# Mamba stage: half of the state readout moved to TensorE by block-diagonal matrices of B

## The chip, the core and the metric

One NeuronCore of a Trainium2 chip runs the whole program. Its engines are TensorE (PE, with its weight loads shown apart as PEld), VectorE (DVE), ScalarE (ACT), GpSimd (POOL) and SyncE (SP), which issues transfers. Each has its own instruction queue and works through it in order; they meet at semaphores. The metric is the device time of one execution in microseconds, lower is better. The kernel before: 1312.22 us, the median of 3 runs (1309.91 to 1312.49).

## What is computed

Four layers are applied to x of 32 sequences x 256 steps x 128 channels, each with a layer norm in front and a residual sum behind: linear attention, an FFN, a Mamba layer, the same FFN again. Only the Mamba layer (D_INNER 256, 16 states for each inner channel) is touched:

```python
B_ssm = (xc @ W_xproj)[..., D_STATE:]
delta = jax.nn.softplus(xc @ W_dt + b_dt)
A = -jnp.exp(A_log)
deltaA = jnp.exp(delta[..., None] * A)
dx = delta * xc
def step(s, t):
    dA_t, dx_t, B_t, x_t = t
    s = dA_t * s + dx_t[:, :, None] * B_t[:, None, :]
    y = jnp.einsum('bdn,bn->bd', s, B_t) + Dp * x_t
    return (s, y)
...
y = jnp.transpose(ys, (1, 0, 2)) * jax.nn.silu(z)
return y @ W_out
```

Here `xc` is the silu of a causal convolution of 4 taps over x @ W_in, and the readout is the einsum over the 16 states n.

## The kernel before

x stays in SBUF for the whole program. A unit is 2 sequences, 512 tokens (UC); there are 16 units (NU). In the Mamba stage the 256 inner channels are two halves h of 128 partitions, and tokens lie along the free dimension. The 16 states of one half are taken two at a time (GS = 2), so a unit has NI = 16 passes k: h = k // 8, states 2(k % 8) and 2(k % 8) + 1. A pass on 128 x 1024 elements goes through four engines:

- ACT, `exps` (L1149): the decay exp(delta * A), two instructions of 128 x 512 into PSUM; two slots of 1024 (ND = 2), so a pass's decay can be written only when the scan two passes back is done.
- DVE or POOL, `drive`: dx * B into a slot of `states` (8 slots). POOL does passes 0, 4, 7, 8, 15 (L864), DVE the other 11 (L913).
- DVE, `scan` (L923): the recurrence, in place, one instruction of 1024 elements.
- POOL, `read` (L870): states * B, in place, all 16 passes.
- PE, `reduce` (L970): adds each 512-column state to `ps_y` by a product with the identity. One such float32 product is two PE instructions in the trace, each with its own weight load.

Every engine's order is written out by hand, as a loop over k with the rest of the unit's work hung in at fixed k. On ACT: at k = 2 `silu` of unit u+1 (two table loads and three activations, L1106 to L1117), at 6 and 8 `softplus_dt`, at 9 `scalar_normalise` (L158), at 11 to 13 copies of turned x and of z, at 5 and 14 `copy_dx` (L1140), which puts dx into PSUM for DVE's drives. On DVE: `take_y` (L931), which gates `ps_y`, at k = 11 for the first half and at k = 3 of the next unit for the second; `take_delta` (L905) at 7 and 9; `add_out` (L936) at 10. On PE: `reduce` runs two passes behind (LAG = 2); convolution, B, dt, z and output products stand between. SP spreads B over all partitions (`b_all`) by four broadcast transfers for each unit. Two first and two last units are written out, the other 12 are a hardware loop of 4 units in each round.

## Time and profile before

| | us |
|---|---|
| median of 3 runs | 1312.22 |
| the profiled execution | 1311.65 |
| its span, first to last instruction | 1309.9 |
| busy PE, PEld | 1121.7, 592.4 |
| busy DVE, ACT, POOL | 1178.5, 772.7, 1151.3 |
| granted TensorE clock, mean | 0.955 of full |

Attention fills the span up to about 265 us, the first FFN up to about 333 us, the Mamba stage runs to 1239 us, the second FFN to the end. In a row of a timeline the columns are start, duration, engine, line, operation, output<-inputs, shape and count; a bracket at the end gives the idle time of the engine before it and what ended it. In a row of groups the pair behind the bar is busy time and mean duration of one, and behind the next bar stands idle time. Instructions of one engine that follow each other without a wait overlap a little, so the step from one start to the next is shorter than the duration shown.

### The profile page before, as it was taken

What the parts mean: (1) busy time and instruction counts of PE and PEld (TensorE: products, weight loads), DVE (VectorE), ACT (ScalarE), POOL (GpSimd) and SP (SyncE); (2) the same over time, 40 slices, a digit from 0 to 9 for tenths busy, and PEclk for the clock granted to TensorE, in tenths of its full rate; (3) what the DMA queues carried; (4) which work ended last, traced back from release to release, by engine and by line L of the source; (5) the groups of instructions that cost most, each with busy time, mean ns of one, the idle gap of its engine ahead of it and who ended that gap; (6) DMA issues with size and microseconds to landing.
All of it is one profiled execution on the core that took longest, in us unless ns stands there. A gap on an engine that the chain in (4) does not pass through costs nothing. (4 is left out here: it accounts for less than half of the span.)

```text
span 1309.9 us, 14848 instructions
## 1 busy us (share of the span) xinstructions
PE 1121.7 (86%) x3680; PEld 592.4 (45%) x3680; DVE 1178.5 (90%) x1467; ACT 772.7 (59%) x1365; POOL 1151.3 (88%) x819
## 2 busy tenths in 40 slices
PE   5899999779688898988889889888888988987688
PEld 3676666657233343343333334334333333432366
DVE  4999999879289999999999999999999999899788
ACT  3544444377575756757566575765756657554295
POOL 5888878688189999999999999999999999999796
PEclk9999999979889998989989999998998999989989
DMA  5000000000040303113031130311303113030002
GB/s 179 1 1 0 0 0 0 1 1 2 33 188 39 129 0 130 77 54 130 1 129 77 54 129 0 129 69 62 130 0 129 74 56 129 1 129 0 1 33 97
DMA packets 14816, 78.37 MB, mean 60 GB/s; under 512 B 2848, under 2 KB 3616, under 8 KB 6432
## 3 DMA queue, kind: packets, MB, share of 16 engines
q1 hardware_dynamic: 14752, 77.70, 14.9%
q14 instruction: 47, 0.39, 0.1%
q8 instruction: 17, 0.28, 0.1%
HBM read 72.98 MB, written 4.72 MB: 59 GB/s over the span
## 5 line engine op out<-in xcount | busy, mean ns | idle before, releaser
L870 POOL TENSOR_TENSOR mamba_states<-mamba_states,mamba_b_all 128x1024 f32<-128x1024 f32 x256 | 597.9, 2362 | 31.8 <-DVE mamba_states L923 31.8
L923 DVE TENSOR_TENSOR_SCAN mamba_states<-mamba_decay,mamba_states 128x1024 f32<-128x1024 f32 x256 | 577.2, 2275 | 17.9 <-ACT mamba_decay L1149 17.9
L970 PE MATMUL mamba_ps_y<-mamba_states,ident 128*128 128x512 f32 x1024 | 498.6, 617 | 40.4 <-POOL mamba_states L870 40.3
L1149 ACT ACTIVATE mamba_decay<-mamba_delta,mamba_a_neg 128x510 f32<-128x510 f32 x512 | 331.1, 680 | 201.8 <-DVE mamba_states L923 199.4
L970 PEld LDWEIGHTS mamba_ps_y<-mamba_states,ident 128*128 128x128 f32 x1024 | 193.4, 196 | 304.9 <-issue 213.5
L913 DVE TENSOR_TENSOR mamba_states<-mamba_ps_dx,mamba_b_all 128x1024 f32<-128x1024 f32 x176 | 211.8, 1204 | 11.3 <-ACT mamba_ps_dx L1140 10.9
L864 POOL TENSOR_TENSOR mamba_states<-mamba_dx,mamba_b_all 128x1024 f32<-128x1024 f32 x80 | 188.9, 2361 | 0.2
L625 PE MATMUL att_ps_sum<-att_kv,att_triangle 128*128 128x288 f32 x512 | 142.5, 411 | 18.1 <-POOL att_kv L495 17.3
L495 POOL TENSOR_TENSOR att_kv<-att_qk,att_v_one 128x1152 f32<-128x1152 f32 x64 | 137.8, 2174 | 8.9 <-DVE att_qk L538 7.6
L625 PEld LDWEIGHTS att_ps_sum<-att_kv,att_triangle 128*128 128x128 f32 x512 | 91.6, 191 | 49.7 <-POOL att_kv L495 21.7
L970 PE MATMUL mamba_ps_y<-mamba_xc,mamba_d_diag 128*128 128x512 f32 x64 | 45.4, 798 | 70.4 <-DVE mamba_y_gated L931 70.4
L556 DVE TENSOR_REDUCE att_num_den<-att_prod 128x144 f32<-128x1152 f32 x64 | 91.0, 1422 | 12.4 <-ACT att_prod L719 11.2
L547 DVE TENSOR_TENSOR att_prod<-att_ps_sum,att_qk 128x576 f32<-128x576 f32 x128 | 94.3, 737 | 5.7 <-PE att_ps_sum L625 5.6
L377 ACT ACTIVATE ffn_xn<-x_res,ffn_shift,ffn_rstd 128x128 f32<-128x128 f32 x128 | 52.7, 483 | 29.9 <-POOL ffn_shift L247 29.9
L970 PE MATMUL mamba_bank_b<-mamba_xt,mamba_w_tap 128*128 128x512 f32 x128 | 59.8, 591 | 0.0
L970 PE MATMUL mamba_ps_t<-mamba_xt,mamba_w_tap 128*128 128x512 f32 x128 | 57.9, 594 | 0.0
L857 POOL TENSOR_TENSOR mamba_dx<-mamba_delta,mamba_xc 128x1024 f32<-128x1024 f32 x16 | 37.6, 2348 | 21.9 <-DVE mamba_delta L905 21.9
L158 ACT ACTIVATE att_xn<-x_res,att_shift,att_rstd 128x128 f32 (+1 forms) x64 | 26.3, 482 | 49.7 <-POOL att_shift L149 49.7
L510 POOL TENSOR_TENSOR att_att<-att_num_den,att_inv_den 128x256 f32<-128x256 f32 x32 | 20.2, 632 | 40.0 <-DVE att_inv_den L562 40.0
L970 PEld LDWEIGHTS mamba_ps_y<-mamba_xc,mamba_d_diag 128*128 128x128 f32 x64 | 11.6, 226 | 96.6 <-DVE mamba_y_gated L931 96.1
L613 PE MATMUL att_ps_qkv<-w_qkv,att_xt 128*128 128x384 f32 x128 | 49.4, 511 | 3.1 <-DVE att_qk L538 2.4
L1096 ACT COPY mamba_xt<-mamba_ps_t 128x512 f32<-128x512 f32 x16 | 9.4, 587 | 69.5 <-PE mamba_ps_t L167 69.5
(125 smaller groups left out, 1536.3 us busy)
## 6 DMA issues: line engine op xcount, KB each, us to landing
mamba_b_all<-b_rows SPq DMA_DIRECT2D x64, 1024.0 KB, 7.6
out_x<-x_res SPq DMA_DIRECT2D x16, 256.0 KB, 2.0
x_res<-in_x SPq DMA_DIRECT2D x1, 3584.0 KB, 13.2
x_res<-in_x SPq DMA_DIRECT2D x1, 512.0 KB, 3.6
...
```

The lines of the kernel that those rows point to most:

```text
L377: op = nc.scalar.activation(xn[:, u % 2, j * P:(j + 1) * P], unit(u, j * P, (j + 1) * P), ACT.Identity, bias=shift[:, u % NR, j:j + 1], sc ...
L495: nc.gpsimd.tensor_tensor(kv[:, s, t], k.broadcast_to([P, H, HE, HD]), v.broadcast_to([P, H, HE, HD]), ALU.mult).then_inc(kv_ready, 1)
L547: nc.vector.tensor_tensor(out, sums, q.unsqueeze(3).broadcast_to([P, NBK, HB, HE, HD]), ALU.mult).then_inc(prod_ready, 1)
L556: nc.vector.tensor_reduce(num_den[:, t], prod[:, t, :, :, 0:HD + t], AX_X, ALU.add).then_inc(reduced, 1)
L613: op = nc.tensor.matmul(ps_qkv[:, t, 0:3 * D], xt[:, par, j * P:(j + 1) * P], w_qkv[:], start=True, stop=True)
L625: op = nc.tensor.matmul(ps_sum[:, n % 2, b, 0:BC], triangle[:], kv[:, s, t, h:h + HB].rearrange("p h e d -> p (h e d)"), start=True, stop= ...
L864: nc.gpsimd.tensor_tensor(states[:, k % NSC], dx[:, ph % 2, h, :].unsqueeze(1).broadcast_to([P, GS, UC]), b_all[:, ph % 2, GS * j:GS * (j ...
L870: nc.gpsimd.tensor_tensor(states[:, k % NSC], states[:, k % NSC], b_all[:, ph % 2, GS * j:GS * (j + 1), :], ALU.mult).then_inc(read_out, 1)
L913: nc.vector.tensor_tensor(states[:, k % NSC], ps_dx[:].unsqueeze(1).broadcast_to([P, GS, UC]), b_all[:, ph % 2, GS * j:GS * (j + 1), :], A ...
L923: nc.vector.tensor_tensor_scan(flat, decay[:, k % ND].rearrange("p n s t -> p (n s t)"), flat, 0.0, ALU.mult, ALU.add).then_inc(scanned, 1)
L970: return nc.tensor.matmul(out, lhsT, rhs, start=start, stop=stop)
L1149: op = nc.scalar.activation(decay[:, k % ND, g, :, 1:SEQ], seqs(delta[:, ph % 2, h, :])[:, :, 1:SEQ], ACT.Exp, scale=a_neg[:, h, n:n + 1])
```

## The change

Of the 16 passes, 8 are now *lifted* (k = 0, 1, 4, 5, 8, 9, 12, 13, in pairs called quads) and 8 are read as before (`READS`).

- Lifted passes: POOL no longer reads them. The two passes of a quad share 2048 columns, with 4 states interleaved (`pair`: element stride 4, so drives and scans of DVE reach SBUF in steps of 16 bytes). PE transposes 128 columns at a time (`lift`, 4 transposes into the one bank `ps_st`), ACT copies the bank to SBUF (`copy_lift`, 128 x 512, 4 for each quad and 16 for each unit), and PE multiplies by a block-diagonal matrix of B (`multiply`: 4 products with 32 weight columns, moving 128).
- The matrices come from 8 more transfers of 64 KB each for each unit (`b_diag`), masked by POOL (`mask_b`, 2 instructions of 128 x 512).
- y is now built up with tokens on the partitions. So the other 8 passes are added by transposes (`total`, 8 of 128 columns for each), the skip term, z and the output product are turned as well, y is turned back by PE and copied by ACT (`turn_y`, `copy_y`).
- DVE loses `take_delta` and `add_out`: PE adds by identity products (`sum_delta`, and x_res in `project_out`), ACT copies the result (`copy_delta`, `copy_out`).
- POOL drives passes 2, 3, 6, 7, 10, 11, 14, 15, which are those that it reads; DVE drives the 8 lifted ones.
- The scan is split into two of 512, and decay has three slots of 512 in place of two of 1024.
- `take_y` stands one pass earlier (k = 10 and 2), `silu` one later (k = 3). z has 3 buffers instead of 4; `b_t`, `y_gated` one less. The hardware loops are gone, all units are written out.

```diff
-    ND, NSC = 2, 8
+    ND, NSC = 3, 8
...
+    LIFTED = (0, 4, 8, 12)
...
-    POOL_DRIVES = (0, 4, 7, 8, 15)
+    POOL_DRIVES = (2, 3, 6, 7, 10, 11, 14, 15)
+    POOL_PLAN = {0: (3,), 3: (6,), 4: (7,), 7: (10,), 8: (11,), 11: (14,), 13: (15,), 15: (NI + 2,)}
...
+        def pair(k):
+            if k not in QUAD_OF:
+                return states[:, k % NSC]
+            return quad(k).rearrange("p (t a g) -> p a g t", a=2, g=GS)[:, k % 2]
...
+            def mask_b(u):
+                pool.wait_ge(w_tap_ready, 1)
+                pool.wait_ge(diag_loaded, 16 * QN * NG * (u + 1))
+                for i in range(NG):
+                    nc.gpsimd.tensor_tensor(blocks(b_diag[:, u % 2, i, :]), blocks(b_diag[:, u % 2, i, :]),
+                                            same_t[:].unsqueeze(1).broadcast_to([P, UC // TB, TB]),
+                                            ALU.mult).then_inc(diag_ready, 1)
...
             def scan(u, k):
-                dve.wait_ge(decay_ready, u * NI + k + 1)
...
+                for g in range(GS):
+                    n = GS * (NI * u + k) + g
+                    dve.wait_ge(decay_ready, n + 1)
+                    flat = pair(k)[:, g]
+                    nc.vector.tensor_tensor_scan(flat, decay[:, n % ND].rearrange("p s t -> p (s t)"), flat,
+                                                 0.0, ALU.mult, ALU.add).then_inc(scanned, 1)
...
+            def total(u, k):
+                pe.wait_ge(read_out, reads_to(u, k))
+                for g in range(GS):
+                    for t in range(TU):
+                        op = add(ps_y[:, t * P:(t + 1) * P], states[:, k % NSC, g, t * P:(t + 1) * P],
+                                 consts["ident"][:], stop=k % NJ == NJ - 1 and g == GS - 1, turned=True)
+                op.then_inc(summed, 1)
+
+            def lift(u, q, t):
+                k = LIFTED[q]
+                s = (u * NQ + q) * TU + t
+                pe.wait_ge(scanned, (u * NI + k + 2) * GS)
+                after(pe, lift_copied, s)
+                for b in range(QN):
+                    c0 = (t * QN + b) * P
+                    op = nc.tensor.transpose(ps_st[:, b * P:(b + 1) * P], quad(k)[:, c0:c0 + P], consts["ident"][:])
+                op.then_inc(lifted, 1)
+
+            def multiply(u, q, t):
+                i = GROUPS.index(LIFTED[q] % NJ // 2)
+                s = (u * NQ + q) * TU + t
+                pe.wait_ge(lift_copied, s + 1)
+                pe.wait_ge(diag_ready, u * NG + i + 1)
+                for b in range(QN):
+                    c0 = t * P + b * TB
+                    op = add(ps_y[b * TB:(b + 1) * TB, t * P:(t + 1) * P], b_diag[:, u % 2, i, c0:c0 + TB],
+                             lifted_st[:, s % 2, b * P:(b + 1) * P])
+                op.then_inc(multiplied, 1)
...
+                    for q, k0 in enumerate(LIFTED):
+                        if k == k0 + 2:
+                            lift(u, q, 0)
+                            lift(u, q, 1)
+                        if k == k0 + 3:
+                            multiply(u, q, 0)
+                            lift(u, q, 2)
+                            multiply(u, q, 1)
+                            lift(u, q, 3)
+                        if k == (k0 + 4) % NI and (u > 0 or k0 + 4 < NI):
+                            multiply(u - (k0 + 4) // NI, q, 2)
+                            multiply(u - (k0 + 4) // NI, q, 3)
...
+            def copy_lift(u, q, t):
+                s = (u * NQ + q) * TU + t
+                act.wait_ge(lifted, s + 1)
+                after(act, multiplied, s - 1)
+                nc.scalar.copy(lifted_st[:, s % 2, :], ps_st[:]).then_inc(lift_copied, 1)
+
+            def exps(u, k, g):
                 h, j = divmod(k, NJ)
-                after(act, scanned, u * NI + k - ND + 1)
...
+                n = GS * (NI * u + k) + g
+                after(act, scanned, n - ND + 1)
...
+                        for q, k0 in enumerate(LIFTED):
+                            if k == k0 + 2:
+                                copy_lift(u, q, g)
+                            if k == k0 + 3:
+                                copy_lift(u, q, GS + g)
+                    if k == 3 and nxt:
+                        silu(u + 1)
...
+                    if k == 13 and nxt:
+                        copy_dx(u + 1, 0)
```

ACT around the silu of the next unit, early in the stage. Before (`mamba_decay` is exps, ACT_TABLE_LOAD stands at both ends of silu, the last copy is copy_dx):

```order
L1149 ACTIVATE mamba_decay<-mamba_delta,mamba_a_neg 128x2x255 x8
L1106 ACT_TABLE_LOAD
L1110 ACTIVATE mamba_xc<-mamba_ps_t,conv_b 128x512
L1112 ACTIVATE mamba_xc<-mamba_bank_b,conv_b 128x512
L1116 ACTIVATE mamba_z_gate<-mamba_z_gate 128x1024
L1117 ACT_TABLE_LOAD
L1149 ACTIVATE mamba_decay<-mamba_delta,mamba_a_neg 128x2x255 x4
L1123 COPY mamba_b_t<-mamba_ps_t 16x512
L1149 ACTIVATE mamba_decay<-mamba_delta,mamba_a_neg 128x2x255 x2
L1140 COPY mamba_ps_dx<-mamba_dx 128x512
```

The same place now (`mamba_lifted_st` is a lift copy):

```order
L1284 ACTIVATE mamba_decay<-mamba_delta,mamba_a_neg 128x2x255 x5
L1276 COPY mamba_lifted_st<-mamba_ps_st 128x512
L1284 ACTIVATE mamba_decay<-mamba_delta,mamba_a_neg 128x2x255
L1276 COPY mamba_lifted_st<-mamba_ps_st 128x512
L1284 ACTIVATE mamba_decay<-mamba_delta,mamba_a_neg 128x2x255
L1276 COPY mamba_lifted_st<-mamba_ps_st 128x512
L1284 ACTIVATE mamba_decay<-mamba_delta,mamba_a_neg 128x2x255
L1276 COPY mamba_lifted_st<-mamba_ps_st 128x512
L1220 ACT_TABLE_LOAD
L1225 ACTIVATE mamba_xc<-mamba_ps_t,conv_b 128x512
L1227 ACTIVATE mamba_xc<-mamba_bank_b,conv_b 128x512
L1231 ACTIVATE mamba_z_gate<-mamba_z_gate 128x1024
```

Four copies of lifted states stand between the exps ahead of silu, and the two exps that follow it are those of pass 5, where they were those of pass 4.

PE from pass 14 to the sum that the gating of a unit waits for. Before (`ident` products add states, `mamba_w_tap` ones are the convolution, `mamba_d_diag` opens the next sum):

```order
L970 MATMUL mamba_ps_y<-mamba_states,ident 128x512 x4
L970 MATMUL mamba_ps_t<-mamba_xt,mamba_w_tap 128x512 x4
L970 MATMUL mamba_ps_y<-mamba_states,ident 128x512 x2
L970 MATMUL mamba_bank_b<-mamba_xt,mamba_w_tap 128x512 x2
L970 MATMUL mamba_ps_y<-mamba_states,ident 128x512 x2
L970 MATMUL mamba_bank_b<-mamba_xt,mamba_w_tap 128x512 x2
L970 MATMUL mamba_ps_y<-mamba_states,ident 128x512 x2
L970 MATMUL mamba_ps_y<-mamba_xc,mamba_d_diag 128x512
```

The same place now (`mamba_ps_st` is a lift, `mamba_b_diag` a multiply, 128x128 with `ident` a total):

```order
L1082 MATMUL mamba_ps_st<-ident,mamba_states 128x128 x8
L1004 MATMUL mamba_ps_t<-mamba_xt,conv_w 128x512 x4
L1007 MATMUL mamba_ps_y<-mamba_lifted_st,mamba_b_diag 32x128 x4
L1082 MATMUL mamba_ps_st<-ident,mamba_states 128x128 x4
L1007 MATMUL mamba_ps_y<-mamba_lifted_st,mamba_b_diag 32x128 x4
L1082 MATMUL mamba_ps_st<-ident,mamba_states 128x128 x4
L1004 MATMUL mamba_bank_b<-mamba_xt,conv_w 128x512 x2
L1007 MATMUL mamba_ps_y<-mamba_lifted_st,mamba_b_diag 32x128 x8
L1007 MATMUL mamba_ps_y<-ident,mamba_states 128x128 x8
L1004 MATMUL mamba_bank_b<-mamba_xt,conv_w 128x512 x2
L1007 MATMUL mamba_ps_y<-ident,mamba_states 128x128 x8
L1007 MATMUL mamba_ps_y<-mamba_d_diag,mamba_xc 128x128 x4
```

Between the first lift of the last quad and the last total stand 16 products with B, 16 transposes of lifts and both parts of the convolution; the remaining two multiplies have slid into pass 0 of the next unit, ahead of the total that take_y waits for.

## Rows read from the trace of the kernel before

**Rows 1.** Busy time by engine over four steady units of the Mamba stage.
```profile
core 0: us, PE busy (x) PEld busy (x) DVE busy (x) ACT busy (x) POOL busy (x), PEclk, DMA share, GB/s
588.17:804.60 216.43, 189.57 (x477) 82.02 (x476) 205.25 (x165) 139.21 (x220) 208.11 (x104) 0.97 0.20 79
```

**Rows 2.** Timeline of DVE from the second pass of a unit on.
```profile
588.17 0.84 DVE L127 BATCH_NORM_STATS2 mamba_stats<-x_res 128x6 f32 x4
...
589.35 1.19 DVE L913 TENSOR_TENSOR mamba_states<-mamba_ps_dx,mamba_b_all 128x1024 f32<-128x1024 f32 x1
590.46 4.46 DVE L923 TENSOR_TENSOR_SCAN mamba_states<-mamba_decay,mamba_states 128x1024 f32<-128x1024 f32 x2
594.84 0.66 DVE L931 TENSOR_TENSOR mamba_y_gated<-mamba_ps_y,mamba_z_gate 128x512 f32<-128x512 f32 x1
595.42 1.21 DVE L913 TENSOR_TENSOR mamba_states<-mamba_ps_dx,mamba_b_all 128x1024 f32<-128x1024 f32 x1
...
600.33 4.47 DVE L923 TENSOR_TENSOR_SCAN mamba_states<-mamba_decay,mamba_states 128x1024 f32<-128x1024 f32 x2 [0.38 <-ACT mamba_decay L1149]
```

**Rows 3.** Timeline of ACT in the same unit.
```profile
592.77 1.30 ACT L1149 ACTIVATE mamba_decay<-mamba_delta,mamba_a_neg 128x510 f32<-128x510 f32 x2 [3.19 <-DVE mamba_states L923]
594.09 1.28 ACT L1106 ACT_TABLE_LOAD   x1
...
598.91 2.52 ACT L1149 ACTIVATE mamba_decay<-mamba_delta,mamba_a_neg 128x510 f32<-128x510 f32 x4
...
606.07 0.67 ACT L1130 ACTIVATE mamba_dt_ln1p<-mamba_bank_b,b_dt 128x512 f32<-128x512 f32 x1
...
608.54 1.28 ACT L1149 ACTIVATE mamba_decay<-mamba_delta,mamba_a_neg 128x510 f32<-128x510 f32 x2
...
615.98 1.63 ACT L158 ACTIVATE mamba_xn<-x_res,mamba_shift,mamba_rstd 128x128 f32 x4
617.54 1.30 ACT L1149 ACTIVATE mamba_decay<-mamba_delta,mamba_a_neg 128x510 f32<-128x510 f32 x2
```

**Rows 4.** Groups of instructions by line, 430 to 1200 us of the span.
```profile
L870 POOL TENSOR_TENSOR mamba_states<-mamba_states,mamba_b_all 128x1024 f32<-128x1024 f32 x227 | 530.4, 2362 | 27.9 <-DVE mamba_states L923 27.9
L923 DVE TENSOR_TENSOR_SCAN mamba_states<-mamba_decay,mamba_states 128x1024 f32<-128x1024 f32 x227 | 511.9, 2275 | 16.7 <-ACT mamba_decay L1149 16.7
L1149 ACT ACTIVATE mamba_decay<-mamba_delta,mamba_a_neg 128x510 f32<-128x510 f32 x454 | 293.6, 680 | 172.8 <-DVE mamba_states L923 170.5
...
L1102 ACT COPY mamba_z_gate<-mamba_bank_b 128x512 f32<-128x512 f32 x13 | 7.6, 586 | 9.3 <-PE mamba_bank_b L970 9.3
```

**Rows 5.** Groups by line, attention and first FFN stage (0 to 340 us).
```profile
L260 POOL TENSOR_TENSOR ffn_k_act<-ffn_relu_k 128x512 f32<-128x512 f32 x16 | 16.8, 1048 | 4.2 <-PE ffn_ps_v L356 4.2
...
L719 ACT COPY att_prod<-att_ps_carry 128x144 f32<-128x144 f32 x32 | 12.9, 404 | 4.1 <-PE att_ps_carry L641 4.1
L714 ACT COPY att_total_q<-att_ps_carry 128x272 f32<-128x272 f32 x32 | 12.4, 386 | 41.6 <-PE att_ps_carry L636 41.6
```

**Rows 6.** Who waited for whom, 430 to 1200 us: total us, times, longest.
```profile
ACT mamba_decay L1149 <- DVE mamba_states L923: 170.5, 96, 3.2
...
DVE mamba_states L923 <- ACT mamba_decay L1149: 16.7, 23, 1.6
...
DVE mamba_y_gated L931 <- PE mamba_ps_y L970: 14.8, 7, 2.4
```

**Rows 7.** Timeline of PE around an output projection.
```profile
447.13 3.60 PE L970 MATMUL mamba_ps_y<-mamba_states,ident 128*128 128x512 f32 x8
450.56 1.95 PE L970 MATMUL mamba_bank_b<-w_out,mamba_y_gated 128*128 128x128 f32 x16
452.34 1.02 PE L970 MATMUL mamba_ps_y<-mamba_states,ident 128*128 128x512 f32 x2
```

**Rows 8.** Weight loads of PE where a product with 16 weight columns begins.
```profile
599.10 0.19 PEld L970 LDWEIGHTS mamba_ps_y<-mamba_states,ident 128*128 128x128 f32 x1 [0.24 <-issue]
600.04 0.11 PEld L970 LDWEIGHTS mamba_ps_t<-mamba_xc,w_b 128*16 128x16 f32 x2 [0.76 <-issue]
```

436 lines of the change are left out of this document (252 added, 184 removed).

## Prediction

> **What bounds the kernel now.** I read the busy time by engine over stretches first, then DVE's timeline of one unit, the waits, and ACT's and PE's timelines where the change touches them. Four steady units of the Mamba stage take 216.43 us, 54.1 each, and in a unit DVE is busy 51.3 (205.25 / 4), POOL 52.0, PE 47.4, ACT 34.8 [rows 1]. So DVE and POOL are nearly full together and ACT is idle for a third of the time; 15 such steps and the two ends make up the stage. DVE idles 2.8 us in a unit; what it waits for by name is ACT's decay and PE's sum for the gating [rows 6]. ACT in turn waits for DVE's scans, 170.5 us over the stretch [rows 6]: it runs ahead and is stopped by its two decay slots. That slack absorbs the long ACT work at silu: two table loads and three activations, from 594.09 to 598.91, 4.8 us, after which DVE waited only 0.38 [rows 2, 3]. The reader should see in [rows 3] that this lead is what the kernel lives on.
>
> **What each engine gains or pays, for each unit.** In a run without waits an instruction costs the step from start to start: a drive of DVE 1.11, a scan 2.19 (4.38 for two), take_y 0.58 [rows 2]; an exp 0.61 ((2.52 - 0.68) / 3) [rows 3, 4]; a lift copy has the shape of the copy of z, 0.59, about 0.5 in such a run [rows 4]; PE's passes 0.43 for 512 moving columns ((3.60 - 0.59) / 7) and 0.11 for 128 ((452.34 - 450.56) / 16) [rows 7].
>
> - DVE: three drives fewer (11 to 8), -3.3; take_delta twice and add_out gone, -1.7 (the 0.58 of take_y for each); sixteen scans become thirty-two of half the length. A DVE element costs 1.04 ns in a drive ((1.11 - 0.58) / 512) and twice that in a scan; the scan's step of 2.19 less 2.13 leaves 0.06, paid 16 times more, +1.0. 51.3 becomes 47.3.
> - POOL: eight reads fewer and three drives more, 5 x 2.3 less (2.36 each, with overlap), and two masks of 1.05, the row of a 128 x 512 product [rows 4, 5]: 52.0 - 11.5 + 2.1 = 42.6. POOL leaves the bound.
> - ACT: 16 lift copies, 2 of delta, 2 of y, 1 of the output, 21 x 0.5 = 10.5. 34.8 becomes 45.3.
> - PE: 64 passes of 512 go, -27.5. Added are 64 transposes for totals, 64 for lifts, 128 passes of 128 for the products with B (64 float32 products, two passes each), 8 to turn y: 264 x 0.11 = 29.0; and 6 passes of 512 for delta and x, 2.6. 47.4 becomes 51.5.
>
> By sums alone DVE would give back 4.0 us in a unit. But ACT had 19 us of slack and has 9, PE 7 and has 3, and a decay lead of 2048 elements has become one of 1536: an exp may start only when the scan three half passes earlier is done.
>
> **The path through a unit.** Time 0 is when DVE turns to pass 3; I carry each queue forward with the steps above and 0.05 to 0.1 for a semaphore.
>
> 1. Silu, at pass 3. The second exp of pass 4 must wait for the first half scan of pass 3 (1.1 + 1.1, so 2.3) and ends at 3.0; the fourth lift copy ends at 3.5, silu at 8.3, the first exp of pass 5 at 9.0. DVE has one drive and four half scans, done at 5.6: it waits 3.4, where it waits 0.38 now.
> 2. DVE's drive 8 in pass 6 needs dx of the second half, which ACT copies behind exps 5, exps 6 and copy_y: DVE waits 0.5.
> 3. Pass 7: two exps, two lift copies and a softplus (606.07 to 608.54, 2.5 [rows 3]) in a row: DVE waits 1.15 at pass 9.
> 4. Softplus again, the norm (615.98 to 617.54, 1.6 [rows 3]), four lift copies and two others: DVE waits 1.15 at pass 12.
> 5. In passes 12 and 13 ACT is behind, copies turned x, then waits about 1.3 for PE to turn y (two multiplies and a total stand ahead of it), and copy_dx of the next unit comes last: DVE, which needs it for drive 0 in pass 14, waits 2.9.
> 6. From the second lift of the last quad, at 41, to the last total PE has 16 passes of 512 columns (eight taps of the convolution) and 60 of 128 (12 transposes of lifts, 32 passes of four multiplies, 16 transposes of two totals): 6.9 + 6.6 = 13.5 without a pause. It finishes at 54.3, when DVE has been ready for take_y since 52.4, for that now stands at pass 2: DVE waits 1.9.
>
> The waits come to 11.0, and 47.3 + 11.0 = 58.3 for a unit against 54.1: +4.2. The unrolled program saves nothing, for the 2.8 us of DVE's idle time are already accounted for by waits on ACT and PE, and I cost its larger code at nothing, as the FFN stage is straight code already. The DMA (8 transfers of 64 KB more, on queues busy a fifth of the time [rows 1]) lies a whole unit ahead of its use: nothing, and if that cover failed, the mask on POOL would hold the products with B.
>
> The sum: 15 x 4.2 = 63, plus about 2 for the ends, where delta and the last output each take a PE step and an ACT copy (0.59) in place of one DVE instruction. The profiled execution took 1311.65 (the median shown is 1312.22, the same within 0.05%): 1311.65 + 65 = 1377.
>
> **Bounds of what the trace does not show.** No DVE row writes SBUF in steps of 16 bytes. Below: nothing, since a drive keeps its 1024 elements, 1.2 us [rows 2]. Above: ACT copies 144 elements into steps of 36 bytes in 404 ns and 272 contiguous ones in 386 [rows 5]; contiguous at 0.83 per element ((587 - 386) / 240) 144 would take 279, so a strided element costs 0.9 ns more. For a drive that is +0.9, 7.1 in a unit, of which waits 3 to 6 swallow most and about 2 stay; if the half scans on quads pay it too, +7.1 more. I take nothing: the nearest rows of DVE itself are the 1.2 of the drive and the scan, whose 2.1 ns for each element leave room for a slower access. The Trainium skill ("Advanced Engine Details and Errata", Memory Cachelines) says that SBUF has 16-byte lines and that a line needs at least two hits for full speed, which is against this layout; ACT's row agrees with it, and by it the time would be that of the strided rival below.
>
> The products with B have 32 weight columns. The nearest row has 16: before its first product the next weights come 0.94 after the last load instead of 0.43, and inside the group they keep the usual step [rows 8]. Above: a small pause at each of 32 changes, some 0.1 each, 3.2 on PE, of which six changes lie on step 6. Below: the four column groups run side by side, a quarter of the price, -10.6 on PE. I take neither: the step of 0.43 inside that group was the full one. The Trainium skill ("TensorEngine Tiling (Array Packing)", Key Properties) has both: changing the tiling mode drains the engine, and tiles work in parallel. The gap in the row agrees with the first; nothing here shows the second.
>
> **Rivals.**
>
> - *Products with B run side by side.* For it: they go to four separate groups of 32 output partitions. Against: no row shows two at once. Wait 6 vanishes and wait 5 loses its 1.3: 58.3 - 3.2 = 55.1, +1.0 a unit, 1311.65 + 15 + 2 = 1329.
> - *Faster: ACT's load is absorbed.* If ACT's queue ran close enough that of the six waits only silu's 3.4 were new and the rest stayed at today's 2.4, a unit would be 47.3 + 5.8 = 53.1, -1.0, 1299. If even silu were hidden, 47.3 + 2.8 = 50.1 and 1254. It decides at waits of 6.8 in total. For it: ACT's sum of 45.3 is below DVE's. Against: ACT cannot bank its idle time in passes 14 to 2 for more than three half scans.
> - *Strided access costs DVE.* Drives alone: 60.3, 1407. With the scans 47.3 + 14.2 = 61.5 of work and at least silu's wait of 3.4: 65, +11, 1478. For it: ACT's row. Against: another engine, and steps of 36 bytes.
> - *The change moves nothing*: not open, since the counts of all four engines change; a time within the noise could come only from waits that happen to sum to 6.8.
>
> **How the numbers follow.** My forecast (1345 to 1400) has 0.42, products side by side 0.17, absorbed 0.17, strided 0.19, and 0.05 for the point between where nothing shows (within 0.2%, what a measurement of this kernel can tell from no change). Slower is 0.42 + 0.17 + 0.19 = 0.78. The range of 1300 to 1450 leaves out most of the fast rival and the scans' part of the strided one.
>
> **What would show it.** A unit (from one norm statistic on DVE to the next) of 58 us; DVE busy near 47 of it; exps that DVE waits for right after silu, about 3.4; take_y waiting on PE; ACT near 45 and POOL near 43 busy. A drive of 2.1 us in place of 1.2 makes the strided rival right. A multiply group of 8 passes in 0.25 instead of 0.86 makes the side-by-side one right. I would be wrong altogether if ACT's copies came between exps without DVE waiting more than 6.8 in a unit.

## The result, and the profile after

The changed kernel takes 1420.04 us (median of 4 runs, 1417.86 to 1421.8) against 1311.88 for the kernel before (1309.91 to 1312.49): a ratio of 1.0826, 95% interval 1.0806 to 1.0847. It is 108 us slower; the forecast was 65 slower. The profiled execution has a span of 1416.1 us. Every ratio below leaves out an execution more than 1.5% above the fastest of its kernel, which is one only, 1419.97 us of the kernel with the earlier silu batch in section 3.

The page of the changed kernel, busy time with its share of the span and the number of instructions, and the costliest groups (busy and mean ns of one, then the idle time just before them):

```profile
PE 1120.6 (79%) x7360; PEld 751.3 (53%) x7360; DVE 1205.2 (85%) x1628; ACT 949.6 (67%) x1701; POOL 1012.8 (72%) x771
...
L974 DVE TENSOR_TENSOR_SCAN mamba_states<-mamba_decay,mamba_states 128x512 f32<-128x512 f32 x512 | 587.3, 1209 | 71.6 <-ACT mamba_decay L1284 71.5
L923 POOL TENSOR_TENSOR mamba_states<-mamba_states,mamba_b_all 128x1024 f32<-128x1024 f32 x128 | 305.0, 2383 | 274.2 <-DVE mamba_states L974 257.6
L1284 ACT ACTIVATE mamba_decay<-mamba_delta,mamba_a_neg 128x510 f32<-128x510 f32 x512 | 345.6, 688 | 158.2 <-DVE mamba_states L974 157.8
L962 DVE TENSOR_TENSOR mamba_states<-mamba_ps_dx,mamba_b_all 128x1024 f32<-128x1024 f32 x128 | 260.5, 2036 | 58.4 <-ACT mamba_ps_dx L1265 58.4
```

The last row is the first finding. The page of the kernel before has this for the same drive:

```profile
L913 DVE TENSOR_TENSOR mamba_states<-mamba_ps_dx,mamba_b_all 128x1024 f32<-128x1024 f32 x176 | 211.8, 1204 | 11.3 <-ACT mamba_ps_dx L1140 10.9
```

The same 1024 elements take 2036 ns where they took 1204. The half scans do not share the fault: at 1209 they cost half of a whole scan in [rows 4] plus some 70 ns of overlap.

Two steady units, cut from the end of one silu wait to the end of the next (busy time by engine with its instructions, granted clock of TensorE, share and rate of the DMA), to be read beside [rows 1]:

```profile
571.72:633.36 61.64, 47.80 (x351) 31.02 (x350) 53.45 (x51) 45.85 (x77) 43.84 (x23) 0.94 0.20 78
633.36:695.00 61.64, 47.75 (x351) 30.87 (x350) 53.45 (x51) 45.80 (x77) 43.85 (x23) 0.94 0.19 78
```

The 54.1 us that the prediction reads from [rows 1] as a unit before is too short: that stretch ends 1.96 us ahead of the fourth unit's end. To the norm statistic at 806.56 it is

```profile
588.17:806.56 218.39, 191.53 (x482) 82.97 (x481) 207.21 (x165) 139.27 (x220) 210.07 (x105) 0.97 0.20 78
```

or 54.6 a unit, with DVE busy 51.8 and POOL 52.5; over eleven units it is 54.4 ((1077.14 - 478.31) / 11). Against these four units the changed kernel's unit of 61.6 is 7.0 longer. The engine columns (PE, PEld, DVE, ACT, POOL) show that POOL fell by 9 and ACT rose by 11, close to the sums; DVE was to fall by 4 and rose by 1.7.

DVE's timeline through the first of these units (start, length, operation, count, idle time before it and who ended it):

```profile
571.72 2.34 DVE L974 TENSOR_TENSOR_SCAN mamba_states<-mamba_decay,mamba_states 128x512 f32<-128x512 f32 x2 [3.53 <-ACT mamba_decay L1284]
574.48 2.01 DVE L962 TENSOR_TENSOR mamba_states<-mamba_ps_dx,mamba_b_all 128x1024 f32<-128x1024 f32 x1 [0.42 <-ACT mamba_ps_dx L1265]
...
578.55 2.03 DVE L962 TENSOR_TENSOR mamba_states<-mamba_ps_dx,mamba_b_all 128x1024 f32<-128x1024 f32 x1
580.42 4.54 DVE L974 TENSOR_TENSOR_SCAN mamba_states<-mamba_decay,mamba_states 128x512 f32<-128x512 f32 x4
586.02 2.34 DVE L974 TENSOR_TENSOR_SCAN mamba_states<-mamba_decay,mamba_states 128x512 f32<-128x512 f32 x2 [1.06 <-ACT mamba_decay L1284]
589.98 0.69 DVE L982 TENSOR_TENSOR mamba_y_gated<-mamba_ps_y,mamba_z_gate 128x512 f32<-128x512 f32 x1 [1.62 <-PE mamba_ps_y L1007]
...
604.93 2.03 DVE L962 TENSOR_TENSOR mamba_states<-mamba_ps_dx,mamba_b_all 128x1024 f32<-128x1024 f32 x1 [1.53 <-ACT mamba_ps_dx L1265]
...
618.77 0.67 DVE L982 TENSOR_TENSOR mamba_y_gated<-mamba_ps_y,mamba_z_gate 128x512 f32<-128x512 f32 x1
```

From 578.55 to 580.42 the step of a drive is 1.87 against the 1.11 of [rows 2]. The bracketed waits sum to 8.2 us; before, DVE idled 2.8 in a unit. So the 7.0 us by which this unit is longer are 1.7 of work and 5.4 of waits.

One of these waits is the clock's. The 1.62 on PE at 589.98 stands behind sixteen totals of PE, the first row here; the second row is the same work two units earlier:

```profile
586.62 3.31 PE L1007 MATMUL mamba_ps_y<-ident,mamba_states 128*128 128x128 f32 x16
465.84 1.91 PE L1007 MATMUL mamba_ps_y<-ident,mamba_states 128*128 128x128 f32 x16
```

From 586 to 589 the granted clock was 0.51, the lower of its two levels (1.2 and 2.4 GHz), and in the earlier unit it was 1.00 there. That unit, from 433.19 to 493.45, has no wait on PE in pass 10 and takes 60.3 us in place of 61.6.

PE's timeline around the products with B:

```profile
614.23 0.64 PE L1007 MATMUL mamba_ps_y<-mamba_lifted_st,mamba_b_diag 128*32 128x128 f32 x16
614.80 1.09 PE L1007 MATMUL mamba_ps_y<-ident,mamba_states 128*128 128x128 f32 x8
```

Sixteen passes of 128 moving columns go by in 0.57 us, start to start, at 32 weight columns each; eight passes at 128 weight columns take 0.93. One narrow pass costs 0.036, one full one 0.116. Width alone does not make it cheap, for a product with 16 weight columns in one group kept the full step [rows 8]. That leaves the four column groups running side by side, at a third of the price rather than a quarter. The Trainium skill ("TensorEngine Tiling (Array Packing)", Key Properties) has it that different tiles can work in parallel, and these steps agree.

### The profile page after: what moved, and what is told of

It reads as the page before. It is cut to its first block and busy times, and to the rows that moved or that the text cites. A ratio compares the mean times of both kernels' runs of the same rounds, so it can differ in the third digit from the quotient of the medians.

```text
span 1416.1 us, 22493 instructions
## 1 busy us (share of the span) xinstructions
PE 1120.6 (79%) x7360; PEld 751.3 (53%) x7360; DVE 1205.2 (85%) x1628; ACT 949.6 (67%) x1701; POOL 1012.8 (72%) x771
## 5 line engine op out<-in xcount | busy, mean ns | idle before, releaser
L974 DVE TENSOR_TENSOR_SCAN mamba_states<-mamba_decay,mamba_states 128x512 f32<-128x512 f32 x512 | 587.3, 1209 | 71.6 <-ACT mamba_decay L1284 71.5
L923 POOL TENSOR_TENSOR mamba_states<-mamba_states,mamba_b_all 128x1024 f32<-128x1024 f32 x128 | 305.0, 2383 | 274.2 <-DVE mamba_states L974 257.6
L962 DVE TENSOR_TENSOR mamba_states<-mamba_ps_dx,mamba_b_all 128x1024 f32<-128x1024 f32 x128 | 260.5, 2036 | 58.4 <-ACT mamba_ps_dx L1265 58.4
L917 POOL TENSOR_TENSOR mamba_states<-mamba_dx,mamba_b_all 128x1024 f32<-128x1024 f32 x128 | 304.0, 2375 | 0.1
L1082 PE MATMUL mamba_ps_st<-ident,mamba_states 128*128 128x128 f32 x1024 | 169.0, 290 | 134.3 <-ACT mamba_lifted_st L1276 121.5
L1082 PEld LDWEIGHTS mamba_ps_st<-ident,mamba_states 128*128 128x128 f32 x1024 | 114.9, 146 | 195.0 <-DVE mamba_states L974 101.2
L1276 ACT COPY mamba_lifted_st<-mamba_ps_st 128x512 f32<-128x512 f32 x256 | 149.1, 582 | 73.9 <-PE mamba_ps_st L1082 73.5
L1007 PE MATMUL mamba_ps_y<-ident,mamba_states 128*128 128x128 f32 x1024 | 157.5, 308 | 4.4 <-POOL mamba_states L923 4.3
L1007 PEld LDWEIGHTS mamba_ps_y<-ident,mamba_states 128*128 128x128 f32 x1024 | 136.6, 161 | 35.3 <-issue 25.5
L1007 PE MATMUL mamba_ps_y<-mamba_lifted_st,mamba_b_diag 128*32 128x128 f32 x2048 | 105.7, 293 | 22.4 <-ACT mamba_lifted_st L1276 22.4
L1004 PE MATMUL mamba_bank_b<-mamba_xt,conv_w 128*128 128x512 f32 x128 | 59.9, 592 | 0.0
```

The source lines that it names most:

```text
L917: nc.gpsimd.tensor_tensor(pair(k), dx[:, u % 2, h, :].unsqueeze(1).broadcast_to([P, GS, UC]), b_all[:, u % 2, GS * j:GS * (j + 1), :], ALU ...
L923: nc.gpsimd.tensor_tensor(states[:, k % NSC], states[:, k % NSC], b_all[:, u % 2, GS * j:GS * (j + 1), :], ALU.mult).then_inc(read_out, 1)
L962: nc.vector.tensor_tensor(pair(k), ps_dx[:].unsqueeze(1).broadcast_to([P, GS, UC]), b_all[:, u % 2, GS * j:GS * (j + 1), :], ALU.mult).the ...
L974: nc.vector.tensor_tensor_scan(flat, decay[:, n % ND].rearrange("p s t -> p (s t)"), flat, 0.0, ALU.mult, ALU.add).then_inc(scanned, 1)
L1004: return nc.tensor.matmul(out, lhsT, rhs, start=start, stop=stop)
L1007: return nc.tensor.matmul(out, lhsT, rhs, start=start, stop=stop, is_transpose=turned, skip_group_check=True)
```

## The experiments

They fall into four questions. For each mean unit below, the starts of DVE's first norm statistic are taken over five to seven units: 61.3 us in the changed kernel ((922.46 - 493.45) / 7). What a unit saves is worth about 15 times as much in the time.

### 1. Is the strided write what makes the drive slow, and what is it worth?

In the first run the drives write plain columns and the scan puts them into steps of 16 bytes. The quads share one buffer for it:

```diff
-                nc.vector.tensor_tensor(pair(k), ps_dx[:]...
+                nc.vector.tensor_tensor(states[:, NSC // 2 + k % 2], ps_dx[:]...
-                    nc.vector.tensor_tensor_scan(flat, decay[...], flat,
+                    nc.vector.tensor_tensor_scan(flat, decay[...], drive_in,
```

> The changed kernel, but DVE's drives of the lifted passes write contiguous columns (into two slots of their own), and only the scan writes in steps of 16 bytes; the quads share one output buffer instead of two. If the strided write is what made a drive 2.04 us instead of 1.20: drives back at 1.20, scans of 512 still 1.21, DVE's work in a unit 53.5 - 5.9 = 47.6; part of that returns as waits on ACT, since ACT's queue does not get shorter: a unit of 57 to 59 instead of 61.6, time 1345 to 1385, point 1366. Rival, the drive is slow because other engines' traffic collides with it: drives stay at 2.0 and the time at 1420. Second rival, the scan now pays for the step instead: scans of the quads 1.5 or more.

Measured: 1374.22 (1365.74 to 1378.08), ratio 1.0473 (1.0428 to 1.0517). Its page:

```profile
L975 DVE TENSOR_TENSOR_SCAN mamba_states<-mamba_decay,mamba_states 128x512 f32<-128x512 f32 x512 | 592.1, 1206 | 136.4 <-ACT mamba_decay L1285 73.1 <-PE mamba_ps_st L1083 42.5 <-issue 20.7
L961 DVE TENSOR_TENSOR mamba_states<-mamba_ps_dx,mamba_b_all 128x1024 f32<-128x1024 f32 x128 | 154.7, 1209 | 45.6 <-ACT mamba_ps_dx L1266 45.5
```

The drive is back at 1209 ns, and the scan, which now does the strided write alone, stays at 1206. But this kernel has a wait of its own, 42.5 us on PE's lifts, from the shared buffer. Two more runs take that away (the expectations call the run above e1 and the next one e7). One gives the quads their two buffers back and finds the room in other buffers:

```diff
+        driven = m.sb("driven", [P, 2, GS, UC])
+                nc.vector.tensor_tensor(driven[:, k % 2], ps_dx[:]...
+            att_w = Weights(nc, att_ctx, "att", ...)     # freed after attention
```

> Plain drives as in e1, but into two slots of their own, with both quad buffers kept: room comes from the attention weights, one buffer for ln(1+exp), b_t in the place of xn, and z in five half buffers (silu of z in two instructions). The waits of DVE on PE's lifts in e1 (2.4 us a unit, and 1.0 put down to nothing) should go; those on ACT stay: a unit of 55 to 56, 1325 to 1350, point 1338. Rival: they turn into waits on ACT, 1365 to 1375 as e1.

Measured: 1376.17 (1375.59 to 1378.06), ratio 1.0497 (1.0479 to 1.0514), so the figure of 1338 missed, and the rival's account was right, one microsecond above its range. The 42.5 us on PE's lifts are gone and nothing was gained: the waits on ACT grew in their place, on decays from 73.1 to 109.3 us and on the copy of dx from 45.5 to 63.7.

The other keeps the layout of the change and only walks it in another order, token outside and state inside, so that two elements of each 16 bytes are written one after the other:

```diff
-                nc.vector.tensor_tensor(pair(k), ps_dx[:].unsqueeze(1).broadcast_to([P, GS, UC]),
+                nc.vector.tensor_tensor(pair(k).rearrange("p g t -> p t g"),
+                                        ps_dx[:].unsqueeze(2).broadcast_to([P, UC, GS]),
```

> The changed kernel with the two states of a DVE drive written in turn instead of one after the other: the same 1024 elements to the same places, in the order token, state. Two writes in a row then fall into the same 16 bytes; B is read alternately from two rows 2048 bytes apart. If the write wants two hits in each 16 bytes: drives at 1.2 to 1.3, time 1345 to 1380. If a read of B from far places costs the same: drives stay at 2.0, 1420.

Measured: 1374.74 (1371.87 to 1375.74), ratio 1.0485 (1.0464 to 1.0506). The page, and then one unit of DVE's timeline, from one silu wait to the next:

```profile
L962 DVE TENSOR_TENSOR mamba_states<-mamba_ps_dx,mamba_b_all 128x1024 f32<-128x1024 f32 x128 | 157.2, 1228 | 61.9 <-ACT mamba_ps_dx L1267 61.7
```

```profile
565.58 2.34 DVE L976 TENSOR_TENSOR_SCAN mamba_states<-mamba_decay,mamba_states 128x512 f32<-128x512 f32 x2 [3.53 <-ACT mamba_decay L1286]
568.33 1.24 DVE L962 TENSOR_TENSOR mamba_states<-mamba_ps_dx,mamba_b_all 128x1024 f32<-128x1024 f32 x1 [0.42 <-ACT mamba_ps_dx L1267]
...
578.49 2.34 DVE L976 TENSOR_TENSOR_SCAN mamba_states<-mamba_decay,mamba_states 128x512 f32<-128x512 f32 x2 [1.06 <-ACT mamba_decay L1286]
...
589.39 2.34 DVE L976 TENSOR_TENSOR_SCAN mamba_states<-mamba_decay,mamba_states 128x512 f32<-128x512 f32 x2 [1.15 <-ACT mamba_decay L1286]
591.89 2.34 DVE L976 TENSOR_TENSOR_SCAN mamba_states<-mamba_decay,mamba_states 128x512 f32<-128x512 f32 x2 [0.16 <-ACT mamba_decay L1286]
596.00 1.24 DVE L962 TENSOR_TENSOR mamba_states<-mamba_ps_dx,mamba_b_all 128x1024 f32<-128x1024 f32 x1 [1.77 <-ACT mamba_ps_dx L1267]
...
609.59 0.69 DVE L984 TENSOR_TENSOR mamba_y_gated<-mamba_ps_y,mamba_z_gate 128x512 f32<-128x512 f32 x1 [1.09 <-PE mamba_ps_y L1009]
...
622.81 2.34 DVE L976 TENSOR_TENSOR_SCAN mamba_states<-mamba_decay,mamba_states 128x512 f32<-128x512 f32 x2 [3.52 <-ACT mamba_decay L1286]
```

The same addresses, 1228 ns in place of 2036. So it is the order of the writes that costs, and it is worth 1420.04 - 1374.74 = 45.3 us. The Trainium skill ("Advanced Engine Details and Errata", Memory Cachelines) asks for two hits on each 16-byte line of SBUF; the drives agree, with 0.8 ns an element as the price of one hit, while the scan, at one hit for each line too, shows no price (1209 and 1206 ns).

This timeline is the kernel that the forecast described, with a free drive, and its six waits are here at the passes where they were put. It is the shorter kind of unit, 57.2 us; four of the six units from 489.30 on are of 58.4, and in these the wait in pass 9 is 2.2 and not 1.06. There the granted clock was 0.57 during PE's products with W_dt (3.17 us for four passes from 627.28, against 1.88 from 570.04 in the shorter unit). A mean unit is 58.0 us ((837.48 - 489.30) / 6).

### 2. Does the shorter decay lead or the unrolling cost anything?

Both are parts of the change that can be put on the kernel before. The unrolled kernel before:

```diff
+def all_units(eng, body, period=2):
+    for u in range(NU):
+        body(u, u % period, u == 0, u == NU - 1)
```

> The kernel before with all 16 units of the Mamba stage written out and nothing else. My theory: DVE's idle time is all waits on ACT and PE, so 1312 within 2 us. Rival (the loops cost something that the unrolling gave back): 1300 to 1308. Other rival (fetching the longer code costs): over 1316.

Measured: 1310.86, ratio 1.0002 (0.9992 to 1.0012). And with half scans and three half buffers of decay on top of that:

```diff
-    ND, NSC = 2, 8
+    ND, NSC = 3, 8
-        decay = m.ps("decay", [P, ND, GS, SU, SEQ])
+        decay = m.ps("decay", [P, ND, SU, SEQ])
```

> The kernel before, units written out, with the scan split into two of 512 and three decay slots of 512 instead of two of 1024; nothing lifted. My theory (the shorter lead of ACT over DVE makes each long ACT stretch a wait): the wait after silu rises from 0.4 to between 1.5 and 2 us, and the split adds 1.0 of DVE work: +2.0 to 2.7 a unit, 1340 to 1353. Rival (the lead is harmless as long as ACT has no additional work): only the 1.0 of the split, 1327 or less.

Measured: 1313.51, ratio 1.0021 (1.0011 to 1.003), where I had expected 1340 to 1353. DVE's waits from 450 to 1200 us in this kernel:

```profile
DVE mamba_states L919 <- ACT mamba_ps_dx L1148: 15.4, 12, 1.3
DVE mamba_y_gated L939 <- PE mamba_ps_y L978: 10.5, 11, 2.0
DVE mamba_states L931 <- ACT mamba_decay L1157: 1.6, 5, 0.5
```

Only 1.6 us on decays, where the unrolled kernel alone has 24.8 in that stretch. The likely reason is the finer grain: ACT may start an exp after half a scan and not after a whole one. Two things limit this run. Its granted clock was 0.97 from 477.70 to 1078.71 against 0.94 in the unrolled kernel, so a small price may be hidden. And its ACT has none of the change's copies to do: the lead that the forecast blamed is harmless on the kernel before, and this says nothing yet of the changed one.

### 3. Is it the load of ACT, or the place of its bursts?

One kernel leaves out ACT's copies of lifted states after the first two, and PE does not wait for them:

```diff
-                pe.wait_ge(lift_copied, s + 1)
+                pe.wait_ge(lift_copied, min(s + 1, 2))
+                if s >= 2:
+                    return
```

> The changed kernel without ACT's copies of lifted states, but for the first two of the whole run: PE transposes and multiplies as before and waits for no copy, so the lifted half of the readout is wrong. ACT loses 8 us of 45.8 in a unit. My theory (ACT's queue is behind DVE's 8.2 us of waits): DVE keeps 53.5 of work, the waits fall to 3 to 4, nearly all after silu: a unit of 57, time 1345 to 1360. Rival (the strided drives are the whole cost and ACT's copies fit into its idle time): 1410 to 1420.

Measured: 1408.62 (1408.06 to 1414.34), ratio 1.0745 (1.0727 to 1.0763). My figure of 1345 to 1360 missed. One unit of it:

```profile
554.29:615.91 61.62, 49.91 (x351) 31.88 (x350) 53.46 (x53) 37.80 (x60) 43.82 (x24) 0.89 0.21 78
```

ACT has 8 us less to do and this unit is as long as before the edit. The granted clock is 0.89 where it was 0.94, PE is busy 2.1 more, and DVE's wait on PE in pass 10 grew from 1.62 to 2.56, while the silu wait fell by only 0.5. Other units of the same run are shorter: that from 677.53 takes 59.0 at a clock of 0.94 and has no wait on PE in pass 10, against 60.3 for the unit of the changed kernel without that wait. So leaving out the copies gave 1.3 us of a unit, and half-clock stretches took most of it back. The load of ACT as a whole is not what makes the unit long, but this run shows it less cleanly than its time suggests.

The silu batch one place earlier, in pass 1, where DVE has two drives and the gating behind it:

```diff
-                    if k == 3 and nxt:
+                    if k == 1 and nxt:
                         silu(u + 1)
-                    act.wait_ge(summed, reads_to(u - 2, NI - 1))
+                    act.wait_ge(summed, reads_to(u - 2, NJ + 2))
```

> The changed kernel with silu of the next unit at pass 1 of ACT instead of pass 3 (and its guard on xc only as far as it needs, to the total of pass 10 of the unit before). Theory after the runs so far: the 3.5 us that DVE waits after silu do not come from the lead of three half slots but from the place: behind pass 3 DVE has 3.4 us of work until it needs the next new decay (half a pass, then a pass without a drive), behind pass 1 it has 5.7. Expected: that wait falls below 1 us, a unit of 58.5 to 60 instead of 61.6, 1375 to 1398. Rival (some loop through the unit other than ACT sets its length, so that a wait taken away comes back elsewhere, as without the copies): 1412 or more.

Measured: 1405.88 (1390.22 to 1419.97), ratio 1.0682 (1.0591 to 1.0773), above what I expected and scattered. The silu wait falls to 0.3. Rows of two successive units show what came for it:

```profile
569.43 2.02 DVE L962 TENSOR_TENSOR mamba_states<-mamba_ps_dx,mamba_b_all 128x1024 f32<-128x1024 f32 x1 [1.27 <-ACT mamba_ps_dx L1265]
...
583.26 0.69 DVE L982 TENSOR_TENSOR mamba_y_gated<-mamba_ps_y,mamba_z_gate 128x512 f32<-128x512 f32 x1
...
628.87 2.02 DVE L962 TENSOR_TENSOR mamba_states<-mamba_ps_dx,mamba_b_all 128x1024 f32<-128x1024 f32 x1 [2.79 <-ACT mamba_ps_dx L1265]
...
644.38 0.69 DVE L982 TENSOR_TENSOR mamba_y_gated<-mamba_ps_y,mamba_z_gate 128x512 f32<-128x512 f32 x1 [1.62 <-PE mamba_ps_y L1007]
```

In the first unit the dx wait is 1.27 and the gating waits for nothing; in the next they are 2.79 and 1.62. The units run from 58.0 to 61.5 us, and an execution is a mixture of them. What separates them is the clock that TensorE was granted: 0.97 in the unit of 58.0 from 550.96, 0.89 in those of 61.4 and 61.5 from 669.80, with the same instructions. The executions go the same way: 1390.22 us at a mean clock of 0.933, 1401.36 at 0.923, 1410.40 at 0.909. Why the clock falls in one unit and not in the next stays open.

On the kernel with plain drives and both buffers (e7) the same edit gives more:

> e7 with silu at pass 1. If both are independent: DVE's work 47.7 and waits of about 4 to 5 in a unit, 52 to 53, 1280 to 1305, under the kernel before. If ACT's queue (45.8 of work) and PE's set the pace: a unit of 54 to 55, 1310 to 1330.

Measured: 1349.28 (1347.87 to 1352.04), ratio 1.03 (1.0282 to 1.0318), 27 us below its base but above both expectations. By its median this is the fastest form of the change that I ran, and it is still 3% behind the kernel before. Its trace has the clock's part most plainly. Two whole units, a stretch inside the second, then the waits of DVE in the first of them and in the second between pass 3 and pass 6:

```profile
545.36:600.41 55.05, 44.41 (x351) 28.41 (x350) 47.73 (x53) 45.54 (x78) 43.71 (x24) 1.00 0.22 88
712.23:770.07 57.84, 48.37 (x351) 31.38 (x350) 47.95 (x53) 45.49 (x78) 43.73 (x24) 0.91 0.21 83
722.00:730.00 8.00, 7.55 (x55) 4.88 (x54) 6.87 (x7) 4.19 (x8) 8.00 (x4) 0.50 0.01 2
```

```profile
563.07 1.23 DVE L963 TENSOR_TENSOR mamba_driven<-mamba_ps_dx,mamba_b_all 128x1024 f32<-128x1024 f32 x1 [1.20 <-ACT mamba_ps_dx L1270]
...
725.79 1.23 DVE L977 TENSOR_TENSOR_SCAN mamba_states<-mamba_decay,mamba_driven 128x512 f32<-128x512 f32 x1 [0.41 <-ACT mamba_decay L1289]
727.74 2.34 DVE L977 TENSOR_TENSOR_SCAN mamba_states<-mamba_decay,mamba_driven 128x512 f32<-128x512 f32 x2 [0.72 <-ACT mamba_decay L1289]
732.84 1.23 DVE L963 TENSOR_TENSOR mamba_driven<-mamba_ps_dx,mamba_b_all 128x1024 f32<-128x1024 f32 x1 [2.75 <-ACT mamba_ps_dx L1270]
```

The instructions are the same, DVE, ACT and POOL are busy as long, and the unit is 2.8 us longer. In the slow stretch the waits are 3.88 where they were 1.20, which is 2.7 of it: lifts take PE twice as long, ACT's copies wait for them, and DVE waits for what stands behind the copies on ACT. Over eleven units the mean is 56.2 ((1108.20 - 490.08) / 11), so 1.1 us a unit are half-clock stretches here.

### 4. Can the waits that are left be taken away?

Here I gave ACT a real lead: six half buffers, the three new ones in SBUF since PSUM is full, on the kernel whose drives write in pairs.

```diff
+        decay_ps = m.ps("decay", [P, 3, SU, SEQ])
+        decay_sb = m.sb("decay_sb", [P, ND - 3, SU, SEQ])
```

> This run: the changed kernel with drives that write the token outside and the state inside (two writes in each 16 bytes), with six half buffers of decay (three in PSUM, three in SBUF) where there are three, and with memory freed for them; the silu batch stays in pass 3. With three buffers this unit is 57.25 us (DVE busy 48.1, waits 9.2: 3.53 before silu's decay, 1.06 + 1.15 + 0.16 on decays, 0.42 + 1.77 on the copied dx, 1.09 on the sum of y). Theory A (the waits on decays come from a lead of only 1536 elements): three more halves are 3.4 us of DVE work, so the silu wait falls to about 0.2, those on decays to 0, and what is left is about 3.3 us of dx and y waits plus what moves up: unit 52 to 54, time 1300 to 1330. Theory B (the chain from the lifts on PE through ACT's copies and back sets the length, and each wait reappears elsewhere, as when the copies were left out): 1355 to 1375. Theory C (decays in SBUF cost: the scan or the exponential is slower there, or GpSimd is slowed by more traffic): 1375 or more, with the scan above 1.21 us or GpSimd's passes above 2.38 us.

Measured: 1509.95 (1509.69 to 1510.78), ratio 1.1522 (1.1502 to 1.1541), the third of the expectations. The costliest groups of DVE between 450 and 1250 us:

```profile
L979 DVE TENSOR_TENSOR_SCAN mamba_states<-mamba_decay_sb,mamba_states 128x512 f32<-128x512 f32 x193 | 417.8, 2199 | 23.4 <-ACT mamba_decay_sb L1291 23.4
L979 DVE TENSOR_TENSOR_SCAN mamba_states<-mamba_decay,mamba_states 128x512 f32<-128x512 f32 x193 | 224.6, 1201 | 6.9 <-ACT mamba_decay L1291 6.9
```

Those of POOL:

```profile
L919 POOL TENSOR_TENSOR mamba_states<-mamba_dx,mamba_b_all 128x1024 f32<-128x1024 f32 x97 | 285.7, 2945 | 0.0
```

And the two forms of the scan, with the shortest, median and longest duration in ns:

```profile
L979 DVE TENSOR_TENSOR_SCAN mamba_states<-mamba_decay,mamba_states x193: 1185/1197/1230, 449.1 to 1247.8; 128x512 f32<-128x512 f32 x193
L979 DVE TENSOR_TENSOR_SCAN mamba_states<-mamba_decay_sb,mamba_states x193: 1186/2193/3341, 450.2 to 1248.9; 128x512 f32<-128x512 f32 x193
```

The waits on decays fall to a third (30.3 us in 800, where the three-buffer kernel has 92.5). The longer lead can have done that, and so can the slower scans, which give ACT more time; this run does not separate the two. But a scan that reads both its operands from SBUF takes 2199 ns in the mean, one with its decay in PSUM 1201; at its best, 1186, the first form is as fast as the second. POOL's drive went from 2375 to 2945. So it is not a slower read but two engines in each other's way: at 611.67 such a scan took 1.19 while POOL stood waiting for DVE, and at 613.92, with POOL at work from 612.94, the next took 2.46. The Trainium skill ("GPSIMD Engine Reference", 1. Specifications) has GpSimd's SBUF interfaces contended by DVE instructions with two SBUF inputs, and these numbers agree. The kernel before already keeps decay in PSUM.

All place moves together on top of the six buffers:

> This run: as the one with six half buffers, and in addition the silu batch in pass 1, the copies of dx to PSUM one place earlier (pass 4 ahead of the copy of y, pass 13 ahead of the copy of z, GpSimd's dx in pass 11), and y taken one pass later (3 and 11, the skip term with it). Theory A (each remaining wait is one of place): the dx waits (0.42 + 1.77) and the y wait (1.09) go as well, the unit comes to DVE's own 48.1 plus about 1.5: time 1255 to 1290, faster than the kernel before (1311). Theory B (the loop through PE and ACT sets the length): 1330 or more. In between, 1290 to 1330: both have a part, and the waits say which.

Measured: 1505.97 (1505.03 to 1506.98), ratio 1.1491 (1.1472 to 1.151). The moves gave 4 us here, under a cost of 135, and say little.

All the moves, that of silu among them, with three buffers in PSUM. The excerpt shows two of them:

```diff
-                    if k == 5:
+                    if k == 4:
                         copy_dx(u, 1)
-                    if k == 2 and u > 0:
+                    if k == 3 and u > 0:
                         take_y(u - 1, 1)
```

> This run: the changed kernel with drives that write the token outside and the state inside, three half buffers of decay in PSUM as in the change, the silu batch in pass 1, the copies of dx one place earlier (pass 4 ahead of the copy of y, pass 13 ahead of the copy of z, GpSimd's dx in pass 11), and y taken in passes 3 and 11. It starts from the unit of 57.25 us with these drives alone, and of 55.05 with silu moved besides (waits of VectorE there: 1.20 + 1.74 on the copied dx, 1.13 on the sum of y, 1.82 + 1.21 + 0.16 on decays). Theory A (dx and y waits are of place): they go, 4.1 us, unit 51 to 52, time 1280 to 1300. Theory B (ScalarE works through its list without a gap from pass 7 to 13 behind the copies from PE, so VectorE meets it at the next decay whatever stands first): unit 53.5 to 55, time 1320 to 1345.

Measured: 1362.51 (1345.19 to 1362.98), ratio 1.0345 (1.0277 to 1.0414). The gating waits for nothing any more and the dx waits are short, but DVE now waits for ACT's decays 109.0 us from 450 to 1250. A unit is 57.9 ((835.49 - 487.83) / 6) against 58.0 without the moves; of the 12 us in the time, 10 come after the last norm statistic, where the second FFN starts 164.5 us later and not 174.7. Theory B had the mechanism, waits that come back on the next decay, but not the size: 57.9 and 1362.51 lie above its 55 and 1345. And the clock has its part again. The profiled execution was granted 0.930 in the mean, below the 0.939 of the kernel at 1349.28, and one execution of this same kernel, at 0.946, took 1345.19. So what the moves of dx and y are worth by themselves is not shown.

Last, half of the change, with only two of a half's eight passes read on PE:

```diff
-    LIFTED = (0, 4, 8, 12)
+    LIFTED = (0, 8)
-    POOL_DRIVES = (2, 3, 6, 7, 10, 11, 14, 15)
+    POOL_DRIVES = (2, 5, 7, 10, 11, 13, 15)
```

> This run: half of the change: of each half of 8 passes only the first two are read by the products on PE (passes 0, 1 and 8, 9; GpSimd reads the other 12), so that ScalarE has 8 copies of lifted states a unit where there were 16, and one group of B matrices is masked. GpSimd drives 7 passes (2, 5, 7, 10, 11, 13, 15), VectorE 9; the drives of the quads write the token outside and the state inside; silu in pass 1, the copy of dx for the next unit ahead of that of z, y taken in passes 3 and 11. Sums by the durations of the profile: VectorE 36.2 of scans + 9 x 1.14 + 2.6 = 49.1 us a unit, GpSimd 12 x 2.37 + 7 x 2.37 + 2.4 + 1.3 + 1.7 = 50.4, ScalarE 45.9 - 4.7 = 41.2, PE below 48. Theory A (what holds the changed kernel up beside its drives is ScalarE's list, which the copies fill): with ScalarE 9 us below VectorE the waits fall to 1 to 2.5 us and the unit is 51 to 53, time 1275 to 1305, faster than the kernel before. Theory B (the length comes from the order between the engines, not from ScalarE's load; GpSimd with 50.4 in a unit is late for its reads): 54 to 57, time 1315 to 1365.

Measured: 1380.01 (1379.3 to 1383.93), ratio 1.053 (1.0511 to 1.0549), slower than both expectations. The timeline of DVE shows a flaw of my edit and not an answer (its granted clock, 0.906 against 0.932 in the changed kernel, is a second difference that I did not separate):

```profile
578.19 2.09 DVE L961 TENSOR_TENSOR mamba_states<-mamba_ps_dx,mamba_b_all 128x1024 f32<-128x1024 f32 x1
...
593.35 1.24 DVE L961 TENSOR_TENSOR mamba_states<-mamba_ps_dx,mamba_b_all 128x1024 f32<-128x1024 f32 x1 [1.27 <-ACT mamba_ps_dx L1264]
```

The drive at 593.35 is of a quad and takes 1.24. The one at 578.19 is of a pass that POOL reads, where the two states lie in plain columns 2 KB apart, and walking them state inside makes every write jump: 2.09. Five of nine drives a unit are of that kind, 5 x 0.83 = 4.2 us of DVE's work. If all of it came back, 15 x 4.2 = 63 would give about 1317, an estimate that no run here confirms. Whether half of the change can be brought level with the kernel before stays open.

## Why the prediction was right or wrong

The direction and the range held: the kernel is slower, and 1420 lies inside 1300 to 1450. The size of 1377 missed by 43, and the step that failed is the one of the bounds: *the strided write, taken at nothing*. The path of the six waits missed too by taking TensorE's clock as full throughout.

- **The strided write.** The upper bound was +0.9 us a drive from ACT's row [rows 5], and DVE measured +0.83 in length (2036 against 1204) and +0.76 in step. I let "the nearest rows of DVE itself" decide, but those write contiguously and say nothing of strides; the only row with a strided write was the one that I set aside. The rule in the Trainium skill ("Advanced Engine Details and Errata", Memory Cachelines), which I also set aside, pointed the same way as that row: it wants two hits on a line. The rival (drives yes, scans no) had 1407 at a unit of 60.3; measured were 1420 and 61.3. That the scans have room for a slower access, which I had used as an argument for both, held for them alone: 1209 and 1206 ns.
- **Products with B, taken at full price.** This missed the other way. Two groups of 8 passes take 0.57 us and not 1.72, PE is busy 47.8 in a unit and not 51.5, half-clock stretches included. The rival's conclusion missed as well: it had a unit of 55.1, and the kernel with free drives has 58.0 with the products side by side. PE's sum was not what the length hung on.
- **The sums.** The unit before, read as 54.1, is 54.6 in that stretch, with DVE at 51.8 and not 51.3; as both are short by 0.5, the difference of 4.2 does not change. ACT 45.3 against 45.85 measured, POOL 42.6 against 43.84 (a mask is 1.29, not the 1.05 of the row with one operand), DVE 47.3 against 53.45; with the drives in pairs, DVE's unit from 565.58 to 622.81 less its 9.2 of waits leaves 48.1.
- **The six waits.** In the kernel with paired drives, forecast and measured: silu 3.4 and 3.53, dx in pass 6 0.5 and 0.42, pass 9 1.15 and 1.06, pass 12 1.15 and 1.31, dx in pass 14 2.9 and 1.77, y in pass 2 1.9 and 1.09. The sum is 11.0 and 9.2, the mean unit 58.3 and 58.0, the time 1377 and 1374.7. So carrying each queue through a unit gave the places and most of the sizes; the last two are short, as PE had less to do. (In the sixth, 41 and 13.5 are 54.5 and not 54.3.) That the times agree within 3 us is partly luck. The measured waits are of a unit at nearly full clock, 57.2, and half-clock stretches, which the path does not have, lengthen most others to 58.4; and fifteen steps of 58.0 against 54.4 are 54 us, so that the ends cost nearer 9 than 2. In the changed kernel itself the slower drives hide the waits of pass 12 and pass 2, and a wait of 1.62 on PE in pass 10 is there that I did not have, in the units where the clock is at half just then.
- **The lead of 1536 elements.** On the kernel before, without the change's copies, it costs 0.21%. Whether it costs something beside them is not shown, since the run with a longer lead slowed the scans. The silu wait depends on place. In the kernel before, DVE has two drives and the gating behind silu [rows 2]; in the change one drive, since GpSimd drives the passes that follow. Moving silu to pass 1 takes the wait away.
- **Unrolling at nothing**: 1.0002.

The whole account in a unit, 61.3 against 54.4: about 3.3 for the strided write after what it hides (61.3 - 58.0), and 3.6 in waits between ACT, PE and DVE. Of these 3.6, silu's place is about 1.8 (58.0 to 56.2 in the kernel with both edits). Another 1.1 is what half-clock stretches add there (56.2 against 55.05 in its units at a clock of 1.00). The kernel before has such stretches too and hardly feels them: written out, it took 1311.05 us at a clock of 0.940 and 1309.07 at 0.954. The last 0.7 no run named. Fifteen times 6.9 is 104 of the 108 us.
